# A transformer layer's opening stage: router logits turned after a four-group matmul, and the first batch's projection, the choice of experts and zero stores placed among the normalising rounds

### Which function is being tuned?

```python
# x: (16, 512, 256) f32; 16 heads of 16; clip 64; 16 experts of width 128, top 2
xn = layernorm(x)
q, k, v = split(xn @ in_proj_weight.T + in_proj_bias)          # 16 heads
scores = (q / 4) @ k.T + take(einsum(q / 4, rel_pe), clip(j - i, -64, 64) + 64)
s = softmax(scores) @ v @ out_w.T + out_b
r = sigmoid(xn @ gate_w + gate_b)                              # router, 16 experts
val, ind = top_k(r, 2); val = val / sum(val)
ffn = xn + mlp(xn, shared) + sum_k val[k] * mlp(xn, expert[ind[k]])
out = x + s * silu(ffn)
```

### What was edited?

The rounds of normalising are unrolled and carry more work. The router's matmul now has the weights (16 columns) as the stationary operand and the turned rows moving; its four row tiles go to four groups of 32 PSUM partitions. ACT copies the result, PE transposes it once (128x128), and DVE adds the bias for round n-2 in round n. Into the rounds go also: the constants (round 1), the load of xT, the projection of batch 0 with its splits and stores, the first three value tiles, the eight zero stores (rounds 2 to 9), and the choice of experts in four quarters (behind rounds 7, 11, 15, 19; rounds 16 to 19 have no rows). The two rows of -1 in opsk come by a DMA instead of a POOL fill. The first pass loses its step 0, and with `projected=True` its steps do no projection; `split`, `evacuate`, `project_qk` and `project_v` are the same functions, called from the rounds.

```diff
-                emit(Step(-1, qd, first=True))
+            if 0 in between:
+                between[0]()
+            for qd in range(1, NQ):
+                emit(Step(-1, qd, first=True, projected=True))
                 if qd in between:
...
+        AHEAD = (Step(-1, 0, first=True), Step(-1, 2, first=True))
+        AHEAD_XT_AT = 2
+        AHEAD_QK_AT = {3: (0, 0), 4: (0, 1), 7: (1, 0), 8: (1, 1)}
+        AHEAD_ITEM_AT = {4: (0, 0), 5: (0, 1), 6: (0, 2), 8: (1, 0), 9: (1, 1), 10: (1, 2)}
+        AHEAD_SPLIT_AT = {5: (0, 0), 6: (0, 1), 7: (0, 2), 9: (1, 0), 10: (1, 1), 11: (1, 2)}
+        AHEAD_V_AT = {10: 0, 11: 1, 12: 2, 13: 3}
+        AHEAD_V_OUT_AT = {11: 0, 12: 1, 13: 2}
+        CONST_AT = 1
+        ZERO_AT = 2
+        CHUNK = 4
+        EXP_LAG, CHOOSE_LAG = CHUNK + 2, CHUNK + 3
+        assert NB >= 16 and NB % CHUNK == 0
+
+        def normalising(norm, after):
+            for n in range(NB + CHUNK):
+                if n < NB:
+                    norm(n, n % 2)
+                after(n)
+
         def pairs(eng, total, emit):
...
-            rounds(sp, NB, store_norm)
-            for to, src in BIAS_RUNS:
-                sp.dma_start(to, src).then_inc(S("bias_zeroed"), 16)
...
+            def after(n):
+                if n == CONST_AT:
+                    sp.wait_ge(S("zeros_done"), 1)
+                    sp.dma_start(order_d.rearrange("(p b) c -> p (b c)", p=P), zeros[:, 0:NBLK].bitcast(U32)).then_inc(S("order_zeroed"), 16)
+                    sp.wait_ge(S("minus_done"), 1)
+                    sp.dma_start(opsk[KROWS:KMAX].rearrange("r a k h l -> r (a k h) l"),
+                                 minus_one[:].unsqueeze(1).to_broadcast([KMAX - KROWS, 2 * NQ * QH, L])).then_inc(S("minus_in"), 16)
+                    sp.wait_ge(S("rel_split"), 1)
+                    for part, (g0, step, cnt_) in K_PART_AT.items():
+                        for k in range(cnt_):
+                            g = g0 + k * step
+                            sp.dma_start(rel_ops[g * HD:(g + 1) * HD, :], relp[:, part, :]).then_inc(S("rel_in"), 16)
+                if 0 <= n - ZERO_AT < len(BIAS_RUNS):
+                    to, src = BIAS_RUNS[n - ZERO_AT]
+                    sp.dma_start(to, src).then_inc(S("bias_zeroed"), 16)
+                if n in AHEAD_SPLIT_AT:
+                    mt, c = AHEAD_SPLIT_AT[n]
+                    store_parts(AHEAD[mt], c)
+
+            assert ZERO_AT + len(BIAS_RUNS) <= NB
+            normalising(store_norm, after)
...
+            g.memset(minus_one[:], -1.0).then_inc(S("minus_done"), 1)
...
-            g.memset(opsk[KROWS:KMAX], -1.0).then_inc(S("att_const"), 1)
...
-            def router(n, u):
-                pe.wait_ge(S("xTn_done"), n + 1)
-                wait(pe, S("logits_done"), n - 1)
-                for j in range(TB):
-                    for k in range(KT):
-                        mm = pe.matmul(ps[4 + u][:, j * NE:(j + 1) * NE], xTn[:, u, j, k], gw_sb[:, k],
-                                       start=k == 0, stop=k == KT - 1)
-                mm.then_inc(S("logits_mm"), 1)
...
+            def norm(n, u):
+                pe.wait_ge(S("xn_done"), n + 1)
+                wait(pe, S("xTn_done"), n - 1)
+                for k in range(KT):
+                    for j in range(TB):
+                        mm = pe.transpose(ps[2 * u + k][:, j * P:(j + 1) * P], xn[:, u, j, k * P:(k + 1) * P], ident[:])
+                mm.then_inc(S("xn_turned"), 1)
+
+            def router(n):
+
+                u = n % 2
+                pe.wait_ge(S("xTn_done"), n + 1)
+                wait(pe, S("logits_done"), n - 1)
+                for k in range(KT):
+                    for j in range(TB):
+                        mm = pe.matmul(ps[4 + u][32 * j:32 * j + NE, 0:P], gw_sb[:, k], xTn[:, u, j, k],
+                                       start=k == 0, stop=k == KT - 1)
+                mm.then_inc(S("router_mm"), 1)
+
+            def turn_logits(n):
+                pe.wait_ge(S("router_T_done"), n + 1)
+                pe.transpose(ps[4 + n % 2][:, P:2 * P], router_T[:, n % 2], ident[:]).then_inc(S("logits_turned"), 1)
+
+            def after(n):
+                if 0 <= n - 1 < NB:
+                    router(n - 1)
+                if 0 <= n - 2 < NB:
+                    turn_logits(n - 2)
+                if n in AHEAD_QK_AT:
+                    mt, j = AHEAD_QK_AT[n]
+                    project_qk(AHEAD[mt], j)
+                if n in AHEAD_V_AT:
+                    project_v(0, AHEAD_V_AT[n])
+
+            pe.wait_ge(S("ident_done"), 1)
+            pe.wait_ge(S("const_in"), 16 * 9)
+            pe.wait_ge(S("router_zeroed"), 1)
+            normalising(norm, after)
+
             def emit(s):
                 for un in range(16):
...
+            def router_rows(n):
+                act.wait_ge(S("router_mm"), n + 1)
+                wait(act, S("logits_turned"), n - 1)
+                a.copy(router_T[:, n % 2], ps[4 + n % 2][:, 0:P]).then_inc(S("router_T_done"), 1)
+
+            def router_exp(c):
+                tiles = slice(c * CHUNK * TB, (c + 1) * CHUNK * TB)
+                act.wait_ge(S("logits_done"), CHUNK * (c + 1))
+                a.activation(g1[:, tiles], logits[:, tiles], ACT.Exp, scale=-1.0).then_inc(S("router_exp"), 1)
...
+            def after(n):
+                if 0 <= n - 1 < NB:
+                    router_rows(n - 1)
+                if n == AHEAD_XT_AT:
+                    act.wait_ge(S("xT_out0"), 16)
+                    load_xT(AHEAD[0])
+                if n in AHEAD_ITEM_AT:
+                    if n == min(AHEAD_ITEM_AT):
+                        act.wait_ge(S("qk_bias_done"), 1)
+                    mt, c = AHEAD_ITEM_AT[n]
+                    evacuate(AHEAD[mt], c)
+                c, r = divmod(n - EXP_LAG, CHUNK)
+                if c >= 0 and r == 0:
+                    router_exp(c)
+
+            normalising(norm, after)
...
+            def norm(n, u):
+                if n == 0:
+                    statistics(n)
+                if n + 1 < NB:
+                    statistics(n + 1)
                 dve.wait_ge(S("rstd_done"), n + 1)
                 wait(dve, S("xn_turned"), n - 1)
-                wait(dve, S(f"xn_out{u}"), 16 * (XS // 2 * i + slot // 2))
...
-            def logits_out(n, u):
-                if is_first(n):
-                    dve.wait_ge(S("const_in"), 16 * 9)
-                dve.wait_ge(S("logits_mm"), n + 1)
-                tiles = bass.ts(n, TB) if not isinstance(n, int) else slice(TB * n, TB * n + TB)
-                v.tensor_tensor(logits[:, tiles], ps[4 + u][:, 0:TB * NE].rearrange("p (j e) -> p j e", e=NE),
+
+            def logits_out(n):
+                dve.wait_ge(S("logits_turned"), n + 1)
+                v.tensor_tensor(logits[:, TB * n:TB * (n + 1)],
+                                ps[4 + n % 2][:, P:2 * P].rearrange("p (j e) -> p j e", j=TB)[:, :, 0:NE],
                                 gb_bc[:].unsqueeze(1).to_broadcast([P, TB, NE]), ALU.add).then_inc(S("logits_done"), 1)
 
-            rounds(dve, NB, norm)
-
-
-            for mt in range(KT):
-                v.tensor_scalar(qk_bias[:, 0, mt:mt + 1], bqk_sb[:, 0, mt:mt + 1], HD ** -0.5, None, ALU.mult)
-                for X in range(2):
-                    v.tensor_tensor(qk_bias[:, 1 + X, mt:mt + 1], bqk_sb[:, 1, mt:mt + 1], rel_sb[:, X:X + 1], ALU.add)
-
-            link(v.tensor_scalar(relf, relx[:], relx[:, NREL - 1:NREL], None, ALU.subtract))
-            link(v.tensor_copy(relp[:, 0], relf))
-            link(v.tensor_tensor(relf, relf, relp[:, 0], ALU.subtract))
-            link(v.tensor_copy(relp[:, 1], relf))
-            v.tensor_tensor(relp[:, 2], relf, relp[:, 1], ALU.subtract).then_inc(S("rel_split"), 1)
-
-            v.memset(OT[:, :], 0.0).then_inc(S("sums_zeroed"), 1)
+            def constants():
+                dve.wait_ge(S("const_in"), 16 * 9)
+                for mt in range(KT):
...
+            def choose(c):
+
+                n = CHUNK * TB
+                tiles = slice(c * n, (c + 1) * n)
+                dve.wait_ge(S("router_exp"), c + 1)
+                sig_c, tmp = sig[:, tiles], tmp64[:, tiles]
+                link(v.tensor_scalar(sig_c, g1[:, tiles], 1.0, None, ALU.add))
+                link(v.reciprocal(sig_c, sig_c))
...
+                rev_b = rev.unsqueeze(1).to_broadcast([P, n, NE])
+                for k, oh_all in ((0, oh1), (1, oh2)):
+                    m, oh = m12[:, k, tiles], oh_all[:, tiles]
+                    link(v.tensor_reduce(m, sig_c, AX.X, ALU.max))
+                    link(v.tensor_tensor(oh, sig_c, per_expert(m), ALU.is_equal))
                     link(v.tensor_tensor(oh, oh, rev_b, ALU.mult))
-                    link(v.tensor_reduce(tmp64, oh, AX.X, ALU.max))
-                    link(v.tensor_tensor(oh, rev_b, per_expert(tmp64), ALU.is_equal))
+                    link(v.tensor_reduce(tmp, oh, AX.X, ALU.max))
```

(171 more changed lines are left out.)

24 lines of the change are left out of this document (4 added, 20 removed).

### What does the profiler show before the change?

How to read it: one execution, slowest core, us unless ns; L and a number is a source line. 1 busy time by engine, 2 the same in 40 slices (tenths; PEclk the granted TensorE clock), 3 DMA queues, 4 the chain that set the end, 5 groups by cost and what they waited for, 6 DMA issues and landing times.

```text
span 2286.9 us, 52472 instructions
## 1 busy us (share of the span) xinstructions
PE 1913.8 (84%) x13779; PEld 1230.5 (54%) x13781; DVE 1611.6 (70%) x5834; ACT 894.2 (39%) x1939; POOL 732.0 (32%) x1044
## 2 busy tenths in 40 slices
PE   5823899999999999998999899999997688887665
PEld 5711555555555555555555555555554566665443
DVE  4569888887888878887888888788873233334566
ACT  1100344444444444444444444444444333332222
POOL 2310122322223222232222332222322444445565
PEclk9985899999999999999999999999999899999899
DMA  7645988888888878888888889788872544446787
GB/s 238 208 165 138 256 217 242 239 238 218 234 234 239 238 218 237 227 239 219 226 226 237 231 229 239 205 233 237 230 186 88 170 128 130 127 132 182 235 254 235
DMA packets 504897, 480.47 MB, mean 210 GB/s; under 512 B 42912, under 2 KB 474288, under 8 KB 504768
## 3 DMA queue, kind: packets, MB, share of 16 engines
q1 hardware_dynamic: 448640, 407.95, 63.9%
q0 software_dynamic: 28448, 44.76, 7.1%
q10 hardware_dynamic: 27680, 26.52, 3.8%
HBM read 278.64 MB, written 199.89 MB: 209 GB/s over the span
## 4 chain that ended last, share of the span: by engine, by line
PE 43%; issue 28%; DVE 13%; DMA 8%; POOL 3%; SPq 2%; ACT 1%; DVEq 1%; ACTq 0%; POOLq 0%
PE bank L784 6%; PE bank L891 6%; PE bank L758 5%; PE bank L730 5%; DMA xT<-xn_cols 4%; DVE dump L1285 4%; PE bank L902 3%; DMA opsq<-mrow 3%; PE bank L842 2%; PE bank L683 2%; PE bank L883 2%; PE bank L734 2%; PE bank L733 2%; PE bank L816 2%; DVE mrest L1284 2%
## 5 line engine op out<-in xcount | busy, mean ns | idle before, releaser
L1032 ACT ACTIVATE probs<-bank 128x512 f32<-128x512 f32 x1024 | 607.2, 597 | 815.4 <-PE bank L734 801.5
L1284 DVE TENSOR_REDUCE mrest<-bank 128x1 f32<-128x256 f32 x1024 | 431.1, 421 | 195.1 <-PE bank L758 163.9
L1285 DVE CUSTOM_DVE_ANT_0 dump<-bank,arena 128x256 bf16<-128x256 f32 x1024 | 424.8, 415 | 0.0
L758 PE MATMUL bank<-opsk,opsq 96*128 96x128 bf16 (+4 forms) x3072 | 374.7, 263 | 25.2 <-DVE mwin L1285 22.4
L730 PE MATMUL bank<-ident,arena 128*128 128x128 f32 x1536 | 353.0, 284 | 0.9 <-ACT probs L1032 0.9
L1297 DVE SCALAR_TENSOR_TENSOR bias_sb<-tri,bank 128x129 f32<-128x129 f32 x1024 | 286.5, 348 | 60.9 <-PE bank L773 60.8
L567 POOL TENSOR_TENSOR parts<-x,parts 128x512 bf16<-128x512 f32 x96 | 111.4, 1160 | 671.0 <-DVE parts L1308 670.7
L730 PEld LDWEIGHTS bank<-ident,arena 128*128 128x128 f32 x1536 | 193.0, 142 | 206.3 <-issue 110.5
L758 PEld LDWEIGHTS bank<-opsk,opsq 96*128 96x128 bf16 (+1 forms) x3072 | 195.2, 102 | 194.9 <-issue 106.5
L733 PE MATMUL bank<-opsq,opsk 98*128 98x64 bf16 (+3 forms) x1024 | 281.7, 275 | 0.0
L734 PE MATMUL bank<-opsq,opsk 98*128 98x448 bf16 (+3 forms) x1024 | 280.4, 274 | 0.0
(11 more groups left out here) (145 smaller groups left out, 2789.9 us busy)
## 6 DMA issues: line engine op xcount, KB each, us to landing
arena<-bias_rows SPq DMA_DIRECT2D x128, 768.0 KB, 9.1
bias_rows<-bias_sb SPq DMA_DIRECT2D x128, 516.0 KB, 5.7
opsk<-qk_parts SPq DMA_DIRECT2D x128, 384.0 KB, 7.9
qk_parts<-parts SPq DMA_DIRECT2D x96, 384.0 KB
qk_parts<-parts SPq DMA_DIRECT2D x96, 256.0 KB
opsq<-qk_parts SPq DMA_DIRECT2D x64, 384.0 KB, 6.9
expert_out<-arena SPq DMA_DIRECT2D x144, 128.0 KB
arena<-bias_rows SPq DMA_DIRECT2D x256, 64.0 KB, 8.9
```

Source lines behind the costliest of these rows:

```text
L758: mm = pe.matmul(bank[to, c0:c0 + m], q[:, h, rows], k[:, X, h, j0:j0 + m], start=True, stop=True)
L1032: a.activation(probs[:, J % 2, h], ST[un % 2][:, :], ACT.Exp).then_inc(S("exp_done"), 1)
L1284: v.tensor_reduce(mrest[:, un:un + 1], FB[un % 3][:, EPITCH:L], AX.X, ALU.max)
L1285: v.tensor_tensor_reduce(dump[:, un % 2, 0:EPITCH], FB[un % 3][:, 0:EPITCH], win[:, s.p1q, window_at(un), 0:EPITCH], 1.0, -3.4028234663852 ...
```

### How long did it take before?

| | before |
|---|---|
| median of three runs | 2308.03 us |
| profiled execution: time / span | 2288.54 / 2286.9 us |
| PE / DVE / ACT / POOL busy over the span | 1913.8 / 1611.6 / 894.2 / 732.0 us |
| one round of normalising (from 42.94 to 49.64 us, DVE logits pass to the next) | 6.70 us |
| ACT copy of turned rows, two instructions (L995) | 1.07 us |
| POOL fill of opsk (L559), starts at 106.85 us | 13.75 us |
| row pass 3 / row pass 15, the last, ends | 33.5 / 122.5 us |
| choice of experts on DVE (L1203 to L1228), 152.1 to 176.9 us, of which the operations from L1208 on | 23.5 us |
| one DVE pass of the choice over 128x1024 / over 128x64 (L1221 / L1224) | 1.22 / 0.23 us |
| one split on DVE (L1304, L1306, L1308) | 0.43 + 0.69 + 0.43 us |
| scores of batch 0, quarter 0 for the attention proper (first step with b = 0) start | about 242 us |
| PE, DVE busy and DMA share, 20 to 60 us | 32.29 of 40, 20.68 of 40, 0.67 |
| PE, DVE busy and DMA share, 150 to 180 us | 2.64 of 30, 28.78 of 30, 0.29 |

### What was predicted before the run?

The prediction took a serial chain in the first 243 of 2287 us as the bound where the change acts. Bias passes 8 us earlier and some 10 us behind them sum to 18 to 20 us saved: 2288 us, range 2262 to 2310.

### Did it help?

The changed kernel takes 2354.84 us (median of four runs, 2353.69 to 2361.18); the kernel before took 2306.09 us beside it. The ratio is 1.02, with a 95% interval of 1.0134 to 1.0266: slower by about 2%, above the range that was forecast.

What follows compares the result with a forecast made beforehand.

Steps and rivals of the forecast that it cites:

- The step that failed: Whole kernel: the change acts only in the first 243 of 2287 us, a serial chain; no later loss counted.
- The opening stage: First 243 us: 8 us gained up to the bias passes and some 10 behind, sum 18 to 20 us.
- A new ring in place of the old: Normalising rounds: VectorE's logits pass for round n-2 waits behind the turning of round n; a 7.0 us round.
- the router's saving: Normalising rounds: the router's matmuls, 3.59 us before, fall to about 0.9; the saved 2.7 us is not banked.
- A quarter of the choice: Choice of experts on VectorE: 8.5 us each, more than a quarter of 23.5, as each operation has a fixed part.
- The last row pass: End of normalising on VectorE: row pass 15 put at 147 us; the 13.01 us pass beside GpSimd's fill is gone.
- the bias passes: Opening, after normalising and choice: begin near 169 us instead of 176.8, 8 us earlier.
- What lies behind them: After the bias passes begin: 4.6 us of splits, quarter 2's load and value projections gone, some 10 us.
- The way to the other side that was named: Opening: TensorE at lower clock, 2.3 us more per round, crowded transfers; bias passes past 200, kernel 2332 us; slower 0.09.
- The 1.95 us for eight turnings: Normalising rounds: TensorE's time to turn the rows, counted as 1.95 us within the 7.0 us round.

### Why was the prediction wrong?

It forecast 2288 us, 2262 to 2310, and the measured time is 2354.84 us, against 2306.09 before.

- **The main cause.** The slowdown comes from where VectorE's loop over batches begins in its instruction list. The change puts 102 more instructions ahead of it. Behind each of the 13 branches back to the loop's head VectorE now executes nine instructions and stands still for 5.9 us in the mean (76.0 us in 13 pieces). TensorE waits with it (6.59 us at one turn), and a round behind such a turn takes 102.0 instead of 96.1 us. Two kernels show from both sides that the place does it: the changed kernel with 154 empty instructions in VectorE's list ahead of the loop took 2277.29 us, 1.3% less than the kernel before, and the kernel before with 102 of them took 2396.14 us, 3.6% more. That the pause is a wait for the next part of the list is read from the instruction packets, which come at the branch and 7 to 8 us behind it, and from its length: 3.4 us in the mean where 29 instructions lay ahead of it instead of nine.
- **The step that failed.** The prediction confined the change to the first 243 of 2287 us and put the loop behind them, whose instructions the diff leaves alone, at no change without a reason. The loop loads xT, the turned input of a batch, once in each of its 14 rounds, and from the first of these loads to the last it took 1317.6 us instead of 1246.7, +71. One more such pause follows behind the last load. Another 5 us were lost in the last stage, from the first store of the output to the end (193.2 us before and 198.3 after). They weren't traced. That stage too moved with the place alone: 187.9 us in the changed kernel with 154 empty instructions, 197.3 with 9.
- **The opening stage: right in its sum, and partly by luck.** The prediction said that the stage would gain 18 to 20 us. The attention's first exponential comes 18.0 us earlier, and the head of round 1 17.3 us earlier. With 154 empty instructions, which take the second pause away, the gain shows at the end: a profiled span of 2264.9 us against 2286.9, and medians of 2277.29 against 2311.34 us for the kernel before run beside it. The luck is in two errors of size that cancel, two points further on.
- **A new ring in place of the old: there, but its length depends on the clock.** It said that VectorE would wait for the turned logits behind the turning of the same round, in rounds of 7.0 us. At a granted clock of mostly 0.50 a round with one evacuation of values (0.41 us) took 7.27 us, with a wait of 3.4 us in it. At 1.00 a round took 5.49 us, with a wait of 2.01; the old round was 6.70. So it holds for the slower rounds alone that the router's saving isn't banked. The router's new form wasn't tried by itself.
- **Sizes inside the opening.** A quarter of the choice was put at 8.5 us; two took 9.0 (107.41 to 116.41) and 8.2 (143.09 to 151.24). The last row pass was put at 147 us and ended at 139.5, before at 122.5; the bias passes were put at 169 and began at 161.8, before at 176.8. So the gain up to the bias passes was put at 8 us and measured 15.0. What lies behind them was put at some 10 us and gave 3 (18.0 less 15.0). These two errors cancel in the sum.
- **The way to the other side that was named: not what decided, and priced on a wrong base.** It said that TensorE would run at the lower clock throughout the rounds, that this would cost 2.3 us more in each, and that the bias passes would begin past 200 us. After, the granted clock is 0.59 to 0.78 in stretches of the rounds (it changes between 0.50 and 1.00), and the bias passes began 15 us early. The 1.95 us for eight turnings, from which the prediction counted its round, is already the price at the lower level:

```profile
L673 PE MATMUL bank<-ident,arena x128: 417/421/473, 16.1 to 124.1; 128*128 128x128 f32 x128
```

  This row of the kernel before gives shortest, median and longest in ns of one turning. After, eight take 1.97 us at a granted clock of 0.50 and 1.10 at 1.00. The profile shows 1.00 for the rounds before as well, but the trace's record of the clock begins only at 144.5 us there, and 0.42 us is the time of one turning at 0.50. In the trace of after the record begins at 21.2 us: ahead of it one turning takes 0.42 us with 1.00 shown, from 21.2 to 28 us 0.27 with 1.00 on record.

The pause behind the branch is in the traces of all six kernels, 2.4 to 2.7 us at the turns at which the profile names no releaser for it. The Trainium skill, Runtime: NRT & Kernel Launch, section Instruction fetch mechanics, says that each engine's list is fetched in blocks, in sequence and ahead of need, and that a taken branch to a target outside the two blocks in hand makes the engine wait for a fetch; the trace agrees with the pause behind the branch. The same section calls the cost of crossing into a next block mostly hidden; the measurements differ. The pause was 5.9 us a turn where nine instructions lay ahead of it and 3.4 us in the mean in the kernel before with 82 empty instructions, where some 29 did. Nothing was seen in the kernel before as it was, where it is 111 by an estimate (nine, and the 102 by which its loop begins earlier in the list).

### What carries over to other kernels?

When a change lengthens or shortens an engine's list ahead of a hot loop, look at that engine's "issue" idle time at each turn of the loop, and compare one round of the loop in both traces before explaining anything in the stage that was edited. A pause that ends with no semaphore, always ahead of the same instruction a few places behind the loop's head, points to the loop's place: shift the list by a few empty instructions where the engine idles anyway and measure again. Here the change is worth -1.3% with the second pause taken away by 154 of them, instead of +2%. With 9 it was -2.1%, but the kernel before was not given a better place, so that this is not the change's worth alone. A forecast of a change that moves a loop in its list should keep some chance for this, in either direction. And a time read from a stretch in which TensorE ran at the lower clock is not its price at the other: compare one operation's time at both levels before using it.

### What did the runs show that was not expected?

- Place alone moved the time by 85 to 93 us: the kernel before went from 2311.34 to 2396.14 us with 102 empty instructions, the changed kernel from 2354.84 to 2261.48 us with 9.
- Lengthening VectorE's list also brought pauses of TensorE, whose list was the same: in the kernel before with 102 empty instructions TensorE stood still twice at each of four turns, 39.3 us in all with no releaser in the profile, and at two turns with 82. The traces of the kernel before, of the changed kernel and of its two shifted forms have none of these. The cause is open.
- In the changed kernel the first packet of instructions of a turn comes within a microsecond of the branch, the next 7 to 8 us behind it. During the second pause the data transfers fill the DMA engines (a share of 1.05 from 514.7 to 521.2 us in the changed kernel). That the second packet comes late for this reason is a reading only; it wasn't tried, and before the change the same gap stands in the same traffic, the DMA share 1.05 from 524 to 530 us.
- Behind such a pause TensorE runs slower for a while. Its granted clock in windows of the changed kernel around one turn (us, then busy times, then the clock, DMA share and GB/s):

```profile
508.00:514.70 6.70, 6.61 (x55) 4.40 (x51) 3.37 (x13) 2.44 (x5) 0.18 (x1) 1.00 0.67 163
514.70:521.20 6.50, 0.41 (x4) 0.14 (x4) 0.31 (x1) 1.02 (x2) 0.00 (x0) 0.87 1.05 261
521.20:525.00 3.80, 3.26 (x17) 2.72 (x18) 3.46 (x15) 1.08 (x2) 0.00 (x0) 0.50 1.11 270
525.00:529.00 4.00, 4.00 (x28) 2.59 (x27) 3.17 (x13) 1.31 (x3) 0.00 (x0) 0.82 0.69 197
529.00:540.00 11.00, 10.32 (x77) 5.20 (x75) 9.01 (x35) 5.83 (x11) 2.13 (x2) 1.00 0.22 73
```

  In the 6.5 us with 0.41 us of work the clock has begun to fall (0.87), in the 3.8 us that follow it is the lower of its two levels (0.50, 1.2 GHz), and one turning of a 128x128 window takes 0.42 us where it took 0.27 ahead of the pause.
